# One turn of the attention: score, filler, score, product, product in place of score, product, score, product, filler

**Profiler page.** The page is one execution under the profiler, slowest core; times in us unless marked ns, Lnnn a source line. Parts: engine busy times, 40 slices in busy tenths (PEclk is TensorE's granted clock), DMA queues, the critical chain, the costliest instruction groups (busy, mean ns, idle before and its releaser), DMA issues.

```text
span 2671.9 us, 118508 instructions; the slowest of 8 cores (2645.4 to 2671.9 us)
## 1 busy us (share of the span) xinstructions
PE 2478.1 (93%) x49952; PEld 1652.4 (62%) x49952; DVE 1434.3 (54%) x3294; ACT 2215.4 (83%) x2169; POOL 431.0 (16%) x519
## 2 busy tenths in 40 slices
PE   4888888889999999999999999999899999999898
PEld 2556666666665666666666666667566656666453
DVE  4444445444655666655555666655455455554367
ACT  5898999999888888889888888888888878888641
POOL 2011000001212122210221211220111011111233
PEclk9999999999999999999999999999999999999899
DMA  5242322111224233312233322231432132312644
GB/s 153 43 74 54 66 54 50 30 23 42 56 50 70 61 61 70 71 49 39 57 70 65 69 59 59 63 67 44 93 67 43 47 56 53 63 51 68 148 109 117
DMA packets 238586, 172.58 MB, mean 65 GB/s; under 512 B 203248, under 2 KB 203248, under 8 KB 238064
## 3 DMA queue, kind: packets, MB, share of 16 engines
q0 software_dynamic: 38944, 108.30, 15.7%
q1 hardware_dynamic: 198544, 56.69, 13.1%
q10 hardware_dynamic: 576, 0.02, 0.0%
HBM read 115.95 MB, written 33.55 MB: 56 GB/s over the span
## 4 chain that ended last, share of the span: by engine, by line
PE 70%; ACT 15%; issue 10%; DVE 2%; DMA 1%; DVEq 1%; ACTq 0%; POOLq 0%; POOL 0%; SPq 0%
PE psF L884 15%; PE psO L848 14%; ACT s_pbuf L1116 14%; PE psA L827 9%; PE psB L827 8%; PE psF L880 8%; PE psF L903 7%; PE psF L919 6%; PE psF L912 1%; PE psF L925 1%; PE psB L829 1%; DMA s_x2T<-s_xns 0%; ACTq L580 0%; POOLq L1292 0%; PE psO L919 0%
## 5 line engine op out<-in xcount | busy, mean ns | idle before, releaser
L1116 ACT ACTIVATE s_pbuf<-psA,s_negb 128x1024 bf16<-128x1024 f32 x1024 | 1142.1, 1115 | 320.2 <-PE psA L829 289.1
L1116 ACT ACTIVATE s_pbuf<-psB,s_negb 128x1024 bf16<-128x1024 f32 x1024 | 1137.1, 1110 | 3.0 <-PE psB L829 2.2
L848 PE MATMUL psO<-s_vaug,s_pbuf 64*128 64x65 bf16 x32768 | 858.0, 191 | 31.1 <-issue 24.5
L848 PEld LDWEIGHTS psO<-s_vaug,s_pbuf 64*128 64x128 bf16 x32768 | 800.3, 95 | 78.1 <-issue 43.0
L884 PE MATMUL psF<-s_tok,s_wset 128*128 128x512 bf16 x2000 | 526.2, 385 | 9.2 <-issue 5.8
L827 PE MATMUL psB<-s_qt,s_kt 64*128 64x256 bf16 x2048 | 388.9, 269 | 67.5 <-ACT s_pbuf L1116 59.7
L827 PE MATMUL psA<-s_qt,s_kt 64*128 64x256 bf16 x2048 | 400.1, 275 | 31.1 <-ACT s_pbuf L1116 27.9
L829 PE MATMUL psA<-s_qt,s_kt 64*128 64x256 bf16 x2048 | 400.9, 276 | 0.0
L829 PE MATMUL psB<-s_qt,s_kt 64*128 64x256 bf16 x2048 | 395.8, 273 | 0.5 <-issue 0.5
L827 PEld LDWEIGHTS psA<-s_qt,s_kt 64*128 64x128 bf16 x2048 | 115.3, 94 | 368.0 <-issue 342.9
L1009 DVE COPY s_osum<-psO 128x260 f32<-128x260 f32 x256 | 109.8, 429 | 378.9 <-PE psO L848 378.2
(11 more groups left out here) (174 smaller groups left out, 2178.8 us busy)
## 6 DMA issues: line engine op xcount, KB each, us to landing
s_xr<-x POOLq DMA_DIRECT2D x48, 512.0 KB, 5.7
mid<-s_xr POOLq DMA_DIRECT2D x32, 512.0 KB, 3.3
s_tok<-x SPq DMA_DIRECT2D x16, 512.0 KB, 20.3
s_xr<-mid POOLq DMA_DIRECT2D x16, 512.0 KB, 3.9
y<-s_xr POOLq DMA_DIRECT2D x16, 512.0 KB, 3.2
s_tok<-mid POOLq DMA_DIRECT2D x16, 512.0 KB, 6.6
y<-s_tok POOLq DMA_DIRECT2D x16, 512.0 KB, 3.2
s_wset<-wq_a POOLq DMA_DIRECT2D x16, 256.0 KB, 5.0
```

The lines of the kernel that those rows point to most:

```text
L848: mm = q.matmul(psO[:, r * 512 + a * 65:r * 512 + (a + 1) * 65], pbuf[64 * r:64 * r + 64, o:o + 128], vaug[64 * r:64 * r + 64, v0 + hh * 6 ...
L1116: q.activation(pbuf[:, (n % RING) * 1024:(n % RING + 1) * 1024], psS[n % 2][:, :], AF.Exp, bias=negb[:, c % 4:c % 4 + 1], scale=0.125).the ...
```

**Timings so far.**

- time, median of 3: 2673.1 us (2671.38 to 2673.86)
- profiled execution: 2673.44 us, span of its slowest core 2671.9 us
- TensorE (PE) busy: 2478.1 us, 93%
- ScalarE (ACT) busy: 2215.4 us, 83%
- VectorE (DVE) busy: 1434.3 us, 54%
- GpSimd (POOL) busy: 431.0 us, 16%
- exponentials, L1116: 2048 of 1.11 us

**Task.**

```python
def attn_a(x):                        # attn_b: the same with its own weights, no biases
    q, k, v = heads(x @ Wq.T + bq), heads(x @ Wk.T + bk), heads(x @ Wv.T + bv)   # 16 heads of 64
    a = softmax(q @ k.T / 8) * head_mask
    return (a @ v) @ Wo.T + bo

def ffn(x):                           # 8 experts of rank 16, the top two are used
    logits = x @ router_w.T + router_b
    w = softmax(where(logits < second_largest(logits), -1e9, logits))
    return x @ base_w.T + base_b + 2 * sum_e(w[e] * (x @ lora_A[e]) @ lora_B[e])

x = x + attn_a(layernorm(x))          # x: 16 x 2048 x 1024, f32
x = x + ffn(layernorm(x))
x = x + attn_b(layernorm(x))
x = x + ffn(layernorm(x))
```

**Patch.** The first score of the turn is placed, then the filler, then the second score, then the products of the two steps before the turn. The special turn of batch 0 (the second of every four), in which both scores came before the products, goes with it. Matmuls, waits and buffers of a step are unchanged; `fill` runs at another point of its cost model's clock and so may choose other pieces.

```diff
                 first = (8 * p + h) * 64 + i
 
-                late = p == 0 and i % 8 == TURNS[0]
-                for n in range(first, first + many):
-                    s.score(n)
-                    if n >= 2 and not late:
-                        s.pv(n - 2)
-                if late:
-                    for n in range(first, first + many):
-                        s.pv(n - 2)
+                s.score(first)
                 i += many
                 if p == 0 and (64 * h + i) % 24 == 0 and tiles:
                     s.todo.append(tiles.pop(0))
                 target = min(s.spent + many * MOST[p], PACE[p] * (64 * h + i))
                 s.fill(target, proj, proj_total * min(1.0, i / PROJ_END))
+                s.score(first + 1)
+                for n in range(first - 2, first):
+                    if n >= 0:
+                        s.pv(n)
             s.drain(proj, keep=len(s.todo) if h < 7 or p == 3 else 0)
```

**Outcome.** The kernel now needs 0.99% less time.

The changed kernel takes 2647.26 us (median of 4, 2639.89 to 2651.55) beside 2673.48 us: the ratio is 0.9901, interval 0.988 to 0.9923, so it is 26 us faster.

What follows compares the result with a forecast made beforehand. ScalarE was taken to bound the first batch of attention, TensorE to lead in the later ones. Gains of 12 us (special turns) and 2 us (VectorE) sum to 14 us: 2659 us predicted, range 2635 to 2688.

Steps and rivals of the forecast that it cites:

- TensorE's own sum: In each turn on TensorE: the work stays and a product after a product takes what one after a score takes; no change.
- The special turns: First batch, one turn in four: removing 64 turns that each start an exponential 0.19 us after ScalarE fell idle gains 12 us.
- The loop is alike in both orders: Loop tying the engines: two exponentials, one filler, two scores, some 0.25 us of product either way; long-filler phases hardly move.
- The shorter wait of the product that opens a block of eight steps: At block starts: one more score, about 0.22 us, gives VectorE time to empty the accumulators; an estimated 2 us gain.
- The strongest way to the other side: Odd exponentials also need a product; if a quarter of 428 waits (700 to 2500 us) end 0.25 us later, 2700 us.

**Why the prediction was right in direction and half right in size.**

The forecast was 14 us faster, from the special turns of the first batch (12 us) and a shorter wait for VectorE (2 us), with no change in the later batches; measured were 26 us. **The main cause: with the filler between the two scores, and with filler pieces planned for that order, TensorE loses less in turns with long fillers, above all because scores wait less for exponentials there (20.4 us in the later three batches, 34.9 us before).** Those batches are 18.7 us shorter, and the first, where the special turns went, 12.6 us. With the new order in the later three batches alone the kernel took 0.9925 of the time before, with it in the first batch alone 0.9968; with the filler in the same place but a product ahead of the second score, 1.0026 (0.999 to 1.0062). So the reason given for the direction bore out for a third of the gain at most; that the later batches, which were said hardly to move, went the same way was luck.

**TensorE's own sum: right.** It was said not to move. By median intervals from the first matmul of a piece to the first of the next, in batch 1 of core 5, the turn before is score-product 229, product-score 251, score-product 217, product-filler 346 ns: 1043 in all. After, score-product 229, product-product 250, product-score 250, score-filler 315: 1044. The change of form ahead of the filler costs some 0.09 us either way (346 beside 251, 315 beside 229). The Trainium skill, "TensorEngine Tiling (Array Packing)", Tiling Modes, says that a change of the tiling mode drains TensorE; the trace agrees in that the first matmul behind a change starts these 0.09 us later.

**The special turns: right in kind, too large.** Score, score, product, product, filler was said to starve ScalarE by 0.19 us, 64 times, 12 us. With these turns made ordinary and nothing else changed the kernel took 0.9973 of the time, 7 us less, and the batch was 6.5 us shorter. ScalarE's idle time ahead of the exponential behind such a turn fell from 18.3 to 9.0 us (mean of the cores, intervals of exponentials beyond 1.015 us, excesses over 1.5 us left out): 0.15 us each, of which 2 to 3 us were not kept. So the 0.19 us were mis-sized twice: beside the usual 1.01 us from one exponential to the next, a special turn lost 0.29 us (18.3 / 64), and an ordinary turn in its place still loses 0.14 us. The new order brings the whole batch 12.6 us, for it also helps the other turns: by the same measure ScalarE's idle time over all of the first batch is 40.8 us before, 32.5 us without the special turns and 25.7 us with the change.

**"The loop is alike in both orders": this step failed.** It was said that two exponentials, one filler, two scores and some 0.25 us of a product bound both orders alike, so that batches with long fillers would hardly move. They gave 18.7 us. An ordinary turn (score, product, score, product, filler) with five filler matmuls in the kernel before (core 5, batch 1):

```profile
663.67 0.27 PE L827 MATMUL psB<-s_qt,s_kt 64*128 64x256 bf16 x1
...
664.24 1.25 PE L903 MATMUL psF<-s_wow,s_aoT 128*128 128x512 bf16 x5
664.76 1.11 ACT L1116 ACTIVATE s_pbuf<-psB,s_negb 128x1024 bf16<-128x1024 f32 x1
665.42 0.28 PE L827 MATMUL psA<-s_qt,s_kt 64*128 64x256 bf16 x1
...
665.65 0.41 PE L848 MATMUL psO<-s_vaug,s_pbuf 64*128 64x65 bf16 x16
665.97 1.11 ACT L1116 ACTIVATE s_pbuf<-psA,s_negb 128x1024 bf16<-128x1024 f32 x1
666.01 0.27 PE L827 MATMUL psB<-s_qt,s_kt 64*128 64x256 bf16 x1
```

The product at 665.65 would let the second score start 0.25 us later, at 665.90. It starts at 666.01, 0.14 us after the exponential of 664.76 ends at 665.87: 0.11 us lost. The same place with the change:

```profile
648.40 1.11 ACT L1113 ACTIVATE s_pbuf<-psA,s_negb 128x1024 bf16<-128x1024 f32 x1
648.87 0.28 PE L824 MATMUL psB<-s_qt,s_kt 64*128 64x256 bf16 x1
...
649.10 0.66 PE L845 MATMUL psO<-s_vaug,s_pbuf 64*128 64x65 bf16 x32
649.61 1.11 ACT L1113 ACTIVATE s_pbuf<-psB,s_negb 128x1024 bf16<-128x1024 f32 x1
649.65 0.27 PE L824 MATMUL psA<-s_qt,s_kt 64*128 64x256 bf16 x1
```

The products end their 0.50 us at 649.60 and the score starts at 649.65: 0.05 us lost. The shortest turn that the loop of waits allows follows from these rows and their neighbours. Before, a score's exponential starts 0.55 us after the score; two exponentials (1.01 us from start to start, then 1.11 us to the end) and 0.14 us later a second score may start, whose place in the turn is 0.48 us behind the first: 0.55 + 1.01 + 1.11 + 0.14 - 0.48 = 2.33 us. With the change the exponential starts 0.74 us after the second score, and the next turn's first score stands 0.73 us behind it: 0.74 + 2.26 - 0.73 = 2.27 us. A turn with five filler matmuls has 2.23 us of work: 1.75 from the second score at 663.67 to the next first score at 665.42, and 0.48 from first to second score. So the prediction counted 0.25 us for a product that costs ScalarE only 0.74 - 0.55 = 0.19 us, and these 0.06 us of a turn count wherever a filler has five matmuls, whose 2.23 us of work are shorter than either loop; with six a turn has 0.22 us more, longer than both.

The table has the sums over the later three batches (less the last pair of heads, mean of the cores): what the intervals between the starts of a turn's pieces exceed the undisturbed ones, in turns that have, like the turn before them, fillers worth at least 3.5 matmuls of 512 columns. Its last three columns are kernels with the new order and the filler pieces planned for the old one; with the old order and the pieces planned for the new one; and with the filler behind the first score but a product ahead of the second (there the mean of cores 4 to 7, as the others had a lower granted clock, 0.965 to 0.968 beside 0.990 to 0.992). The filler's row moves by several us with the interval taken as undisturbed, the scores' row by less than 1 us in its first four columns:

| us lost in ordinary turns | before | changed | new order, old pieces | old order, new pieces | product ahead of second score |
|---|---|---|---|---|---|
| first or second score after a product, for an exponential | 34.9 | 20.4 | 20.5 | 28.8 | 35.2 + 12.6 |
| in and around the filler | 22.9 | 18.0 | 34.3 | 46.0 | 20.2 |
| all | 59.9 | 38.9 | 55.3 | 77.8 | 69.4 |

The new order brings the scores' waits to 20 us with either set of pieces; only with its own pieces are the fillers not late. Turns with small fillers, and the ones behind them, lose as much as before (69.8 and 68.0 us). In the second of the later batches the scores' waits of the table halve too (12.6 to 6.0 us), but the batch is only 0.6 us shorter; some 7 us more were lost there in and around fillers of all sizes, and why was not tried.

The profile's own list of waits, which goes by gaps between the records of an engine, shows the reverse; here are the scores' waits for exponentials, 640 to 2480 us, of the slowest core before, then after (us, times, longest):

```profile
PE psA L827 <- ACT s_pbuf L1116: 18.5, 45, 0.8
PE psB L827 <- ACT s_pbuf L1116: 16.5, 50, 0.5
```
```profile
PE psB L824 <- ACT s_pbuf L1113: 35.9, 58, 3.0
...
PE psA L824 <- ACT s_pbuf L1113: 4.0, 6, 0.8
```

These stand in or behind turns with small fillers (31.3 of 34.0 us before and all 33.2 us after, mean of the cores without the last pair of heads), where next to nothing was gained. The intervals are needed because busy time does not show the gain either: TensorE is 93% busy before and 92% after. The Trainium skill, "Perfetto Trace Analysis", Identifying the Most-Contended Engine, says that matmul busy time is not a good measure of how close a kernel is to the roofline, because matmuls are pipelined. The trace agrees that the share says little here, and the wait of 0.11 us above cannot be seen in it: the products that start at 665.65 are shown to 666.06, past the start of the score that waited, at 666.01.

**The other choice of filler pieces: not priced at all.** The plan is made by a cost model whose clock the change moves. With the new order and the old pieces the later batches were 10.9 us longer than before and the fillers waited 22.1 us for VectorE (2.5 before, 2.6 with the change); with the old order and the new pieces they were 35.9 us longer, the fillers waited 30.8 us and the kernel took 1.0129 of the time. The new order with the old pieces took 0.9947 of the time, with its own 0.9901. Why the other order's pieces find VectorE late was not isolated. In the first batch the new order pays with either set: it took 565.3 us before, 547.0 us with the old pieces and 552.7 us with its own.

**The shorter wait of the product that opens a block of eight steps: partly moot.** It was said to find VectorE done sooner, for 2 us. Its wait for VectorE in the later batches (to the last pair of heads) goes from 10.1 us to 0.4, but 8.6 of them stood in or behind turns with small fillers, where the sum did not change. How much of the time it is worth was not isolated, so whether 2 us was the right size stays open.

**The strongest way to the other side** was that odd exponentials, waiting for one product more, land 0.25 us late on the path. They do start later behind their score (0.74 beside 0.55 us), yet ScalarE's waits from 700 to 2500 us did not rise, from 235.7 us in 428 waits to 223.8 in 442 and 9.3 in 8, and TensorE leads there.

**The end** gives back 6.0 us, which no term had. It is 108 us long in each kernel whose later batches have the old pieces (107.8 to 108.3 us, four kernels) and 114 us with the new ones (114.3 to 114.6, three), in either order. With a product ahead of the second score the pieces are nearly the new ones up to the end, but the matmuls behind the last exponential are those of the kernel before, and the end takes 108.9 us (cores 4 to 7). So the end goes with what the plan leaves for it. What in that is slower was not tried.

**What to carry to other kernels.**

Write down the loop of waits for both orders from the starts of instructions, to a few hundredths of a microsecond, before calling them alike: by the loop of waits 0.06 us in a turn of 2.3 us stand behind most of what the later batches gained. Where one program plans the order of several engines, an order and the work planned around it are one change; judge them together, and cross them to see which of the two pays.

**What the runs showed that was not expected.**

Filler pieces planned for one order of the turn and run in the other cost more than the new order gains. With the new order and the old pieces fillers waited 22.1 us for VectorE and the later batches were 10.9 us longer than before; with the old order and the new pieces it was 30.8 us and 35.9 us. The change itself makes them 18.7 us shorter.
